# A decoder layer on eight cores: the gate weights' high and low parts moved behind other steps on ScalarE and POOL, the down weights' low parts behind the normed rows

**Profile.** The page is one execution under the profiler, slowest core; times in us unless marked ns, Lnnn a source line. Parts: engine busy times, 40 slices in busy tenths (PEclk is TensorE's granted clock), DMA queues, the critical chain, the costliest instruction groups (busy, mean ns, idle before and its releaser), DMA issues.

```text
span 158.8 us, 3653 instructions; the slowest of 8 cores (154.5 to 158.8 us)
## 1 busy us (share of the span) xinstructions
PE 118.7 (75%) x1212; PEld 99.7 (63%) x1212; DVE 100.2 (63%) x203; ACT 69.6 (44%) x112; POOL 53.1 (33%) x62
## 2 busy tenths in 40 slices
PE   1999999884999545025932597768999999999940
PEld 1677765563896533024821585546899999999940
DVE  0319977975437887886996719655365563367552
ACT  2179697745257586603105943234613221523100
POOL 6136506166855731061960000011013340352311
PEclk9999999999569995555555569999999999999995
DMA  3995500795000536400000000000000000001002
GB/s 111 190 322 191 126 10 4 229 262 180 2 0 4 143 104 230 119 0 4 0 0 4 0 4 2 4 6 4 4 0 0 0 4 0 0 4 35 33 0 68
DMA packets 4449, 9.54 MB, mean 60 GB/s; under 512 B 1138, under 2 KB 2290, under 8 KB 4163
## 3 DMA queue, kind: packets, MB, share of 16 engines
q1 hardware_dynamic: 4208, 9.13, 19.8%
q10 hardware_dynamic: 191, 0.18, 0.6%
q0 software_dynamic: 32, 0.01, 0.0%
HBM read 8.18 MB, written 1.08 MB: 58 GB/s over the span
## 4 chain that ended last, share of the span: by engine, by line
PE 52%; DVE 17%; issue 12%; ACT 8%; DMA 6%; DVEq 1%; SPq 1%; POOLq 0%; POOL 0%; ACTq 0%
PE max_scores L1115 5%; DMA q<-in_f_wg 5%; PE max_scores L1116 4%; PE max_scores L1117 4%; PE chain L1115 4%; DVE maxima L856 4%; PE chain L1132 4%; PE chain L1116 4%; PE chain L1117 4%; ACT q_rows L618 3%; PE max_scores L1200 2%; PE pv L1249 2%; PE chain L1122 2%; DVE stream L897 2%; PE max_scores L1132 2%
## 5 line engine op out<-in xcount | busy, mean ns | idle before, releaser
L524 POOL TENSOR_TENSOR rstd<-rstd,minus_half 128x1 f32<-128x1 f32 x12 | 6.8, 564 | 57.8 <-DVE rstd L911 57.8
L648 ACT ACTIVATE probs<-scores 128x512 f32<-128x512 f32 x24 | 13.8, 593 | 9.8 <-PE scores L1230 9.2
L1249 PE MATMUL pv<-values,probs 128*64 128x64 f32 x384 | 16.1, 239 | 2.7 <-ACT probs L648 2.5
L856 DVE TENSOR_REDUCE maxima<-max_scores 128x8 f32<-128x512 f32 x23 | 15.1, 686 | 4.7 <-PE max_scores L1200 4.6
L1249 PEld LDWEIGHTS pv<-values,probs 128*64 128x64 f32 x384 | 14.6, 152 | 4.4 <-issue 3.8
L530 POOL TENSOR_TENSOR attn_w_then_hidden<-s_k,attn_w_then_hidden 128x512 fp32r<-128x512 f32 x7 | 9.0, 1288 | 15.3 <-ACT attn_w_then_hidden L689 15.3
L1200 PE MATMUL max_scores<-x_k,q 96*128 96x64 f16 x128 | 7.3, 217 | 6.4 <-DVE q L848 4.2
L1200 PEld LDWEIGHTS max_scores<-x_k,q 96*128 96x128 f16 x128 | 6.1, 114 | 7.9 <-issue 7.6
L689 ACT ACTIVATE attn_w_then_hidden<-s_k 128x512 fp32r<-128x512 f32 x8 | 5.0, 631 | 13.0 <-DVE s_k L944 13.0
L897 DVE TENSOR_TENSOR stream<-chain,stream 128x256 f32<-128x256 f32 x11 | 4.5, 420 | 8.1 <-PE chain L1117 8.1
L1230 PE MATMUL scores<-q,x_k 97*64 97x256 f16 x64 | 7.1, 322 | 3.2 <-DMA q<-maxima_t 2.8
(11 more groups left out here) (185 smaller groups left out, 370.4 us busy)
## 6 DMA issues: line engine op xcount, KB each, us to landing
probs<-in_late_w SPq DMA_DIRECT2D x2, 512.0 KB, 6.7
q<-in_f_wg SPq DMA_DIRECT2D x1, 1024.0 KB, 8.2
q<-in_f_wu SPq DMA_DIRECT2D x1, 1024.0 KB, 10.5
probs<-in_f_wd SPq DMA_DIRECT2D x2, 512.0 KB, 5.8
x_k<-in_x_T SPq DMA_DIRECT2D x2, 256.0 KB, 5.1
stream<-in_x_tok SPq DMA_DIRECT2D x1, 512.0 KB, 9.6
cos_sin<-cos_sin_table SPq DMA_DIRECT2D x1, 512.0 KB, 5.2
k_split_parts<-k SPq DMA_DIRECT2D x4, 128.0 KB
```

The costliest lines, as they stand in the source:

```text
L648: nc.scalar.activation(PT[pr][:, bass.ts(x, 512)], psX[k % 2][:], ACT.Exp).then_inc(L.exp, 1)
L856: nc.vector.tensor_reduce(mx[t][:, bass.ts(m, 8)], max_banks(L, t)[m % len(max_banks(L, t))][:].rearrange("p (c k) -> p c k", k=SEQ), AX_X ...
L1249: last = nc.tensor.matmul(psO[pr][(h % 2) * SEQ:(h % 2 + 1) * SEQ, col:col + VW], PT[pr][:, bass.ts(h, SEQ)], vb(L, t)[:, pr, h * L.VS:h * ...
```

**Old kernel.**

| | us |
|---|---|
| timed runs, median of 3 (lowest to highest) | 161.73 (160.83 to 162.13) |
| profiled execution | 160.37 |
| its span, slowest core (core 2) | 158.8 |
| spans of the cores | 154.5 to 158.8 |
| PE busy (share of the span) | 118.7 (75%) |
| DVE busy | 100.2 (63%) |
| ACT busy | 69.6 (44%) |
| POOL busy | 53.1 (33%) |

**Computes.**

```python
x = layernorm(x + self_attention(x))            # 16 heads of 16, causal, ALiBi bias, biases on q, k, v, o
x = layernorm(x + cross_attention(x, ctx, pos)) # 32 heads of 8, ctx 128 wide, axial RoPE on q and k
x = layernorm(x + (silu(x @ w_gate.T) * (x @ w_up.T)) @ w_down.T)   # hidden 1024
```

**Patch.** Three edits, all of them in the hand-written order of calls and in one wait:

- ScalarE: the two high pieces of `wg`, which stood ahead of and behind `attn_high(S,0,0)`, now both stand behind `attn_high(S,0,1)`.
- POOL: the two low pieces of `wg`, which stood ahead of `by_cos(0)`, now stand behind `inverse_deviation(S,0,0)` and behind `inverse_deviation(S,0,1)`. `by_cos(1)` moves ahead of `zero_values(C,0)`, which moves behind it and `inverse_deviation(S,0,1)`.
- POOL: the low pieces of `wd0` and `wd1` waited for VectorE's part of `spread_q(C,0)`; now they wait for all four `normed` of layer S.

```diff
@@ POOL
         cw.split_low(pool, nc.gpsimd, "wo")
-        fw.split_low(pool, nc.gpsimd, "wg", 0)
-        fw.split_low(pool, nc.gpsimd, "wg", 1)
         by_cos(0)
         inverse_deviation(S, 0, 0)
+        fw.split_low(pool, nc.gpsimd, "wg", 0)
+        inverse_deviation(S, 0, 1)
+        fw.split_low(pool, nc.gpsimd, "wg", 1)
+        by_cos(1)
         zero_values(C, 0)
-        inverse_deviation(S, 0, 1)
-        by_cos(1)
         out_bias(C, 0)
         zero_values(C, 1)
         by_cos(2)
         inverse_deviation(S, 1, 0)
         inverse_deviation(S, 1, 1)
-        pool.wait_ge(C.spread[1], len(C.spreads(1)))
+        pool.wait_ge(S.new, NP * NT)
         fw.split_low(pool, nc.gpsimd, "wd0")
         fw.split_low(pool, nc.gpsimd, "wd1")
@@ ScalarE
         cw.split_high(act, "wo")
-        fw.split_high(act, "wg", 0)
         attn_high(S, 0, 0)
-        fw.split_high(act, "wg", 1)
         plain(0)
         attn_high(S, 0, 1)
+        fw.split_high(act, "wg", 0)
+        fw.split_high(act, "wg", 1)
         plain(1)
```

**Forecast.** Bound on core 2 by ScalarE's wait for gate weights, the clock lost behind it, and VectorE's 2.16 us wait. -1.95 - 2.4 + 2.1 + 0.6 + 1.5 - 2.15 = -2.3: span 156.5, plus 1.57 and 0.8, forecast 158.9; range 156.9 to 161.3.

**After the run.** Change in run time: -2.7%.

| | before | after |
|---|---|---|
| median of 4 timed runs each, us | 161.59 | 157.06 |
| lowest | 160.83 | 156.92 |
| ratio after / before, 95% interval | | 0.973 (0.968 to 0.978) |
| profiled execution | 160.37 | 157.09 |
| its span, slowest core | 158.8 (core 2) | 155.6 (core 7) |

The changed kernel is 4.5 us faster; I had forecast 2.8. A second set of runs gave 0.977 (0.973 to 0.981). In some executions one die has a lower clock throughout; they are left out of every ratio, and of e11_gaps_again and e12_all_late_again only cores 0 to 5 are read.

A forecast was written before the change was run, and what follows sets the result against it.

The forecast's parts named there:

- Step 1: ScalarE, core 2: attn_high(S,0,0) no longer stands behind the gate weights; gain 1.95 us, bounds 0 and 2.2.
- Step 2: TensorE, project(0,1) to rotated(0): core 2 keeps the 2.4 GHz clock as core 0 did; gain 2.4 us.
- Step 3: POOL's second gate low part holds off VectorE's rotated(0); cost 2.1 us, bounds 0 and 4.3.
- Step 4: POOL late after the zero_values(C,0) memsets, so out_bias(C,0) delays rotated(1) by 0.75 us; cost taken 0.6.
- Step 5: New TensorE hole ahead of tile 0's normed-row transposes often loses the clock at about 50 us; cost 1.5 us.
- step 6: wd0 low waits for the normed rows, so normed(S,1,1) starts 2.16 us sooner; gain 2.15 us.
- the 0.8 us that I carried from the profiled execution to the median: A little over half of the 1.36 us by which the timed median lay above the profiled execution, added to the forecast.
- The check on core 0: The steps applied to core 0: +1.85 us, 156.4, leaving the spread among cores about 1 us.
- Rival A: TensorE's clock survives the new hole, so step 5 is zero: 157.4 us, chance 0.25.
- Rival B: POOL doesn't hold off rotated(0), so steps 3 to 5 are zero: 154.7 us, chance 0.05.
- C: Step 6 given back, POOL's down parts meeting VectorE's up parts at another phase: 161.1 us, no change, chance 0.17.
- D: In timed runs gate weights land early and something else makes the slowest core: 163.6 us, chance 0.08.

The follow-up runs named there:

- e11_gaps_again: e3_gate_in_gaps run once more, beside the changed kernel on one chip; no ratio, lowest run 154.8 us.
- e12_all_late_again: e7_bias_and_wd1_late run once more, beside the changed kernel on one chip; ratio 0.951, lowest run 153.3 us.
- e2_gate_only: Changed kernel with the old wait of the down weights' low parts, so the first two edits alone; 159.06 us, ratio 0.989.
- e5_high_part_ahead_again: Changed kernel with the gate's first high piece ahead of attn_high(S,0,0) on ScalarE again; 161.11 us, ratio 0.999.
- e4_second_part_memset: Changed kernel with the gate's second low piece on POOL replaced by a memset, that half left out of the computation; 154.6 us, ratio 0.962.
- e7_bias_and_wd1_late: e3_gate_in_gaps with both out_bias and the second down low piece behind by_cos(3) and VectorE's query spreading; 153.83 us, ratio 0.956.
- e8_hole_filled: Changed kernel with six thrown-away matmuls on TensorE ahead of the transposes of tile 0's normed rows; 157.18 us, ratio 0.977.
- e13_both_holes_filled: e8_hole_filled with six more thrown-away matmuls ahead of project(0,0); 156.28 us, ratio 0.970.
- e1_wait_only: Kernel before with the third edit alone, down weights' low parts waiting for all four normed rows; 159.73 us, ratio 0.992.
- e10_changed_again: The changed kernel run once more, unaltered, in a second set on one chip; 157.69 us, ratio 0.977.
- e3_gate_in_gaps: Changed kernel with the gate's low pieces on POOL moved ahead of by_cos(0) and between the two inverse_deviation of layer S; 154.09 us, ratio 0.960.
- e6_wd1_later: e3_gate_in_gaps with the second down low piece on POOL moved behind out_bias(C,1) and by_cos(3); 154.26 us, ratio 0.958.

**Why the prediction was right, and where it was not.**

Direction and range held; the size was 4.5 us where I said 2.8. Steps 1 to 5 were to cancel (-0.15 us together), with step 6 giving the gain; e2_gate_only measured 1.8 us for them. The gains of steps 1 and 2 came as forecast, the costs of steps 3 to 5 were too high. By its steps:

1. **Step 1** held: the gate weights' landing left the path on every core. `project(0,1)` starts 2.16 us sooner, of which 0.19 is an earlier start of everything (its transposes at 33.91, before at 34.10), so 1.97 against 1.95.
2. **Step 2** held: with 1 it makes -4.58 us, less that 0.19, -4.39 against -4.35. e5_high_part_ahead_again shows both hang on one position.
3. **Step 3**'s mechanism held and e4_second_part_memset shows it. The term was +2.1 and measured 2.59 - 0.69 = 1.90: POOL got in 0.39 us ahead of `rotated(0)`, where I had 0.17 (44.40 against 44.79), for it began directly behind its own `inverse_deviation`.
4. **Step 4** held in its cause and failed in its size. `rotated(1)` is held for 0.48 us, by `out_bias(C,0)`, where I had 0.75. Of the 0.6 that I let reach the rows of q hardly any does: four cores need 21.96 to 21.98 us from `rotated(0)` to the pair, and 21.97 - 1.90 = 20.07 lies within the 19.96 to 20.23 of the cores of before. e7_bias_and_wd1_late takes the delay away and the stretch is 0.1 us shorter.
5. **Step 5** failed in its reason. I took it that the new hole, being longer than 1.43 us, would cost the level. The hole is 1.26 us: of step 3's 1.90 it shows only what goes beyond the slack of the normed rows, 1.90 - 1.26 = 0.64. On core 2 before, the rows did come almost at the last moment; I carried that over, although step 2 gives every core the timing of core 0, where they were ready 0.68 us early. And filling the hole alone changes nothing (e8_hole_filled); both fillings together keep the level (e13_both_holes_filled). The loss is on three cores of eight in the changed kernel, not on all, and its price on cores 4 and 7 is 22.96 - 21.97 = 1.0 us against 1.5 (0.7 against core 3, which keeps it and needs 22.28). Core 2, which loses it earlier, over 48 to 52 us, needs 21.98, so there it cost nothing; core 4 of e2_gate_only, low over the same 48 to 52 us, needs 22.67, so that isn't a rule. Comparing a hole with one other hole by its length was the mistake: the level follows what TensorE did around it as well.
6. **Step 6** held: -2.17 against -2.15. It clears by 0.1 us where I had said 0.3.

So rotated(0) to the pair costs 2.81 instead of 4.2: 0.2 from step 3, 0.5 from step 4, 0.5 from step 5, and 0.2 that lies in single cores (core 2's own 20.15 where most have 20.0, and rounding). Against it stands +0.74 behind the second `x_lo`. That stretch takes 83.7 to 84.9 us on the cores of before and 84.2 to 85.1 on those of after, so it is mostly scatter, with core 2 before on the short side. Together with step 1 and 2's 0.2 this makes the span of 155.6 instead of 156.5. The rest of the miss is the 0.8 us that I carried from the profiled execution to the median: the changed kernel's median lies on its profiled execution (157.06 and 157.09). The scatter that I meant to keep half of probably came from the weights: e1_wait_only, which still waits for them, has its cores 5.8 to 7.2 us apart in its timed runs, e10_changed_again 1.8 to 2.8.

The check on core 0 missed by more than the sum: it was to go from 154.5 to 156.4 us and went to 154.0. Its `rotated(0)` to the pair costs 22.16 - 19.99 = 2.17 us instead of 4.2, which is step 3 and hardly anything of steps 4 and 5.

Rival A gave 157.4, nearest to the time, but isn't what happened: the clock didn't survive on three cores. Rival B (POOL doesn't block) is refuted by 2.59, C by the pair's 2.75 us to `x_lo`, D by the result and by e5_high_part_ahead_again, where the weights land late on some cores and the time is that of before.

**What to carry to other kernels.**

On several cores the time is that of the core with the worst luck. If an in-order engine has a load's first use ahead of work on the path, move the use behind that work even where the average core wouldn't notice. And when part of an engine's queue is moved, look at the neighbour's new phase operation by operation: two-input VectorE work beside a POOL operation that reads SBUF shows as a longer instruction and not as a wait (2.59 us for 0.69), and the same splits one step away (e3_gate_in_gaps) were worth another 3 us.

**What the runs showed of the hardware that I had not expected.**

- Thrown-away products on TensorE made the kernel faster, 156.28 against 157.06 us; with them the clock stays at 2.4 GHz from 52 to 56 us on all cores; half of them, in the first hole only, gave nothing (157.18).
- The same code in one execution lost its level at 48 us on one core, at 53 on two and past 56 on five.
- POOL's `out_bias` holds a two-input VectorE operation off exactly as the weight splits do, and is held itself: it takes 1.27 us where VectorE waits for it in e6_wd1_later, and 1.76 in e3_gate_in_gaps.
